# Attention units: value products of two key tiles together, and three PSUM banks in turn for the transposes

### What is the reference?

```python
rel = adj.T[None] * einsum('bnd,bmd->bnm', x @ Wq0.T, x @ Wk0.T)
rel = rel / norm(rel, axis=2)
x = layernorm(x + einsum('bnm,bmd->bnd', rel, x @ Wv0.T))
q, k, v = (x @ W + b split into 8 heads of 32 for (W, b) in ((Wq, bq), (Wk, bk), (Wv, bv)))
scores = einsum('bqhd,bkhd->bhqk', q, k) / sqrt(32) + (1 - adj) * -1e9
out = einsum('bhqk,bkhd->bqhd', softmax(scores), v).reshape(b, n, 256) @ Wo + bo
x = layernorm(x + out)
```

### Which lines change?

The value products of key tiles r - 1 and r are issued together in the odd units r of groups 1 to 6, and the even units have none. The halves and the row sums of groups 0 to 5 take banks 4, 5 and 7 in turn, in the order of their transposes; groups 6 and 7 keep a fixed bank for each. The waits for a bank name the job that had it before; ScalarE's copies of second halves get a semaphore of their own. ScalarE copies the row sums one unit earlier, ahead of that unit's first half, and VectorE takes the group's output (line 1121) after the masking and the copy of the group's first unit.

```diff
@@ -115,10 +115,47 @@
     return CUT.index(name) + 1
 
 
+def rowsums_at(g):
+
+    return 3 if g == LAST else 4
+
+
+def turn_jobs():
+
+    jobs, banks = [], []
+    for u in range(UNITS):
+        g, r = divmod(u, UPG)
+        new = [("a", u), ("b", u)] + ([("r", g - 1)] if g >= 1 and r == rowsums_at(g) else [])
+        for job in new:
+            banks.append({"a": 4, "b": 5, "r": COLS}[job[0]] if g >= LAST - 1 else (4, 5, COLS)[len(jobs) % 3])
+            jobs.append(job)
+    return jobs, banks
+
+
+TURNS, TURN_BANKS = turn_jobs()
+
+
+def turn_bank(job):
+
+    return TURN_BANKS[TURNS.index(job)]
+
+
+def turned_before(job):
+
+    n = TURNS.index(job)
+    earlier = [i for i in range(n) if TURN_BANKS[i] == TURN_BANKS[n]]
+    return TURNS[earlier[-1]] if earlier else None
+
+
 def act_copies_second(u):
 
     g, r = divmod(u, UPG)
     return r == HPG - 1
+
+
+def seconds_before(u):
+
+    return sum(act_copies_second(i) for i in range(u))
 
 
 def unit(u):
@@ -292,6 +329,7 @@
         turned_b = sem("turned_b")
         pt_a = sem("pt_a")
         pt_b = sem("pt_b")
+        pt_b_act = sem("pt_b_act")
 
         rrow_ready = sem("rrow_ready")
         rexp_ready = sem("rexp_ready")
@@ -694,14 +732,33 @@
                               start=True, stop=True)
                 last.then_inc(scores, 1)
 
+            def wait_second_copies(units):
+
+                pe.wait_ge(pt_b, 1 + units - seconds_before(units))
+                if seconds_before(units):
+                    pe.wait_ge(pt_b_act, seconds_before(units))
+
+            def wait_copied(job):
+
+                if job is None:
+                    wait_drained(("qk", 1, 2))
+                elif job[0] != "b":
+                    pe.wait_ge(pt_a if job[0] == "a" else rT_ready, 1 + job[1] + 1)
+                elif act_copies_second(job[1]):
+                    pe.wait_ge(pt_b_act, seconds_before(job[1] + 1))
+                else:
+                    pe.wait_ge(pt_b, 1 + job[1] + 1 - seconds_before(job[1]))
+
             def turn(u):
 
                 pe.wait_ge(probs, u + 1)
-                for k, (free, turned) in enumerate(((pt_a, turned_a), (pt_b, turned_b))):
-                    pe.wait_ge(free, 1 + u)
+                for k, (half, turned) in enumerate((("a", turned_a), ("b", turned_b))):
+                    wait_copied(turned_before((half, u)))
+                    if (half, u) == ("a", 1):
+                        wait_drained(("qk", 1, 3))
                     for i in range(TH):
                         t = k * TH + i
-                        last = nc.tensor.transpose(PS[:, 4 + k, i * P:(i + 1) * P],
+                        last = nc.tensor.transpose(PS[:, turn_bank((half, u)), i * P:(i + 1) * P],
                                                    nr[:, u % NRING, t * P:(t + 1) * P], ident[:])
                     last.then_inc(turned, 1)
 
@@ -711,7 +768,7 @@
                 hg = unit(g * UPG)[1]
                 if t == 0:
                     pe.wait_ge(pt_a, 1 + (g + 1) * UPG)
-                    pe.wait_ge(pt_b, 1 + (g + 1) * UPG)
+                    wait_second_copies((g + 1) * UPG)
                     pe.wait_ge(o_ready, 1 + g)
                 for j in range(HPG):
                     h = hg * HPG + j
@@ -732,7 +789,7 @@
                         else:
                             pe.wait_ge(rT_ready, 1 + LAST)
                     if t in (0, TH):
-                        pe.wait_ge(pt_b, 1 + units)
+                        wait_second_copies(units)
                     for j in range(HPG):
                         h = (HG - 1) * HPG + j
                         last = mm(PS[j * HD:(j + 1) * HD, HALF_BANK[qi], 0:P], vs[:, t, h * HD:(h + 1) * HD],
@@ -743,9 +800,12 @@
             def turn_rowsums(g):
 
                 pe.wait_ge(rexp_ready, g + 1)
-                pe.wait_ge(rT_ready, 1 + g)
+                if g < LAST - 2:
+                    wait_copied(turned_before(("r", g)))
+                else:
+                    pe.wait_ge(rT_ready, 1 + g)
                 for qi in range(QT):
-                    last = nc.tensor.transpose(PS[:, COLS, qi * P:(qi + 1) * P],
+                    last = nc.tensor.transpose(PS[:, turn_bank(("r", g)), qi * P:(qi + 1) * P],
                                                rexp[:, qi].rearrange("p j d -> p (j d)"), ident[:])
                 last.then_inc(rT_filled, 1)
 
@@ -764,6 +824,7 @@
                 whole = n < 3
                 if n == 0:
                     pe.wait_ge(wo_cut, 2)
+                    wait_copied([job for job, at in zip(TURNS, TURN_BANKS) if at == COLS and job != ("r", LAST - 2) and job != ("r", LAST - 1)][-1])
 
                 pe.wait_ge(o_cut, GROUPS // 2 + n + 1 if whole else GROUPS // 2)
                 for i, t in enumerate(range(*OUT_TILES[n])):
@@ -795,13 +856,14 @@
 
                 if u + 3 < UNITS:
                     score(u + 3)
-                if g >= 1 and r == (3 if g == LAST else 4):
+                if g >= 1 and r == rowsums_at(g):
                     if g >= LAST - 1:
 
                         pe.wait_ge(wo_drained, 1 + g - LAST + 2)
                     turn_rowsums(g - 1)
-                if 1 <= g < LAST:
-                    outputs(g - 1, r)
+                if 1 <= g < LAST and r % 2 == 1:
+                    for t in range(r - 1, r + 1):
+                        outputs(g - 1, t)
                 if g == LAST:
                     for t in ((0, 1), (2, 3), (4,), (5,), (6, 7), (), (), ())[r]:
                         outputs(g - 1, t)
@@ -913,7 +975,7 @@
 
                 act.wait_ge(rT_filled, 1 + g + 1)
                 act.wait_ge(o_ready, 1 + g)
-                act.activation(rT, PS[:, COLS, 0:GQ], ACT.Copy).then_inc(rT_ready, 1)
+                act.activation(rT, PS[:, turn_bank(("r", g)), 0:GQ], ACT.Copy).then_inc(rT_ready, 1)
 
             def last_rowsums_out(qi):
 
@@ -935,17 +997,17 @@
                 if r == 0 and g >= 2:
 
                     act.wait_ge(pv_done, 1 + g - 1)
+                if g >= 1 and r == rowsums_at(g) + 1:
+                    rowsums_out(g - 1)
                 act.wait_ge(turned_a, u + 1)
                 act.activation(pt[:, g % 2, j, 0:TH, qi * P:(qi + 1) * P],
-                               PS[:, 4].rearrange("p (t q) -> p t q", q=P), ACT.Copy).then_inc(pt_a, 1)
+                               PS[:, turn_bank(("a", u))].rearrange("p (t q) -> p t q", q=P), ACT.Copy).then_inc(pt_a, 1)
                 if act_copies_second(u):
                     act.wait_ge(turned_b, u + 1)
                     act.activation(pt[:, g % 2, j, TH:T, qi * P:(qi + 1) * P],
-                                   PS[:, 5].rearrange("p (t q) -> p t q", q=P), ACT.Copy).then_inc(pt_b, 1)
+                                   PS[:, turn_bank(("b", u))].rearrange("p (t q) -> p t q", q=P), ACT.Copy).then_inc(pt_b_act, 1)
                 if u + 2 < UNITS:
                     exps(u + 2)
-                if g >= 1 and r == (3 if g == LAST else 6):
-                    rowsums_out(g - 1)
             for qi in range(QT):
                 last_rowsums_out(qi)
 
@@ -1183,7 +1245,7 @@
             for u in range(UNITS):
                 g, r = divmod(u, UPG)
                 _, _, _, qi, j = unit(u)
-                if r == 0 and g >= 2:
+                if r == 0 and g >= LAST - 1:
                     group_out(g - 2)
                 if u + 2 < UNITS:
                     mask_scores(u + 2)
@@ -1194,7 +1256,9 @@
                 if not act_copies_second(u):
                     dve.wait_ge(turned_b, u + 1)
                     v.tensor_copy(pt[:, g % 2, j, TH:T, qi * P:(qi + 1) * P],
-                                  PS[:, 5].rearrange("p (t q) -> p t q", q=P)).then_inc(pt_b, 1)
+                                  PS[:, turn_bank(("b", u))].rearrange("p (t q) -> p t q", q=P)).then_inc(pt_b, 1)
+                if r == 0 and 2 <= g < LAST - 1:
+                    group_out(g - 2)
                 if u == 0:
                     cut(1, (3,))
                 if g == LAST and r == 5:
```

### What does the profiler show before the change?

One profiled execution on the slowest core, in us unless ns is written; L12 is line 12 of the kernel. 1 busy time (PEld: TensorE's weight loads), 2 busy tenths in 40 slices (PEclk: granted clock), 3 DMA queues, 4 the chain that ended last, 5 costly groups with the idle time before them and its releaser, 6 DMA issues.

```text
span 242.5 us, 4717 instructions; the slowest of 8 cores (239.1 to 242.5 us)
## 1 busy us (share of the span) xinstructions
PE 224.2 (92%) x1774; PEld 166.6 (69%) x1774; DVE 184.2 (76%) x322; ACT 159.8 (66%) x277; POOL 74.4 (31%) x91
## 2 busy tenths in 40 slices
PE   1499999998799999889999999999999999999992
PEld 1398888986599897566666666666666666657771
DVE  0357996469955766999789879788898878996864
ACT  2346768035490224999888888889889887886710
POOL 9000397047460750006031031050130310461262
PEclk9999999999999999999999999999999999999999
DMA  6999940000013424871010010010110100001012
GB/s 135 260 277 316 302 98 3 3 0 0 0 34 88 108 58 105 202 165 52 2 43 24 5 52 11 13 50 9 30 35 4 43 24 0 0 3 46 0 46 87
DMA packets 14501, 16.55 MB, mean 68 GB/s; under 512 B 2960, under 2 KB 11152, under 8 KB 14480
## 3 DMA queue, kind: packets, MB, share of 16 engines
q1 hardware_dynamic: 14480, 16.26, 24.9%
HBM read 8.39 MB, written 1.05 MB: 39 GB/s over the span
## 4 chain that ended last, share of the span: by engine, by line
PE 74%; DVE 9%; POOL 5%; ACT 4%; DMA 3%; issue 2%; SPq 1%; POOLq 0%; DVEq 0%
PE PS L704 25%; PE PS L544 17%; PE PS L718 13%; PE PS L692 11%; POOL QO L440 5%; DMA xTin<-in_xT 3%; PE PS L642 3%; DVE nr L1111 2%; PE PS L738 2%; DVE rel L1012 2%; ACT nr L909 1%; PE PS L564 1%; DVE rf L1020 1%; PE PS L603 1%; DVE w L999 1%
## 5 line engine op out<-in xcount | busy, mean ns | idle before, releaser
L1111 DVE CUSTOM_DVE_ANT_0 nr<-PS,negmask 128x1024 f32<-128x1024 f32 x64 | 77.9, 1218 | 6.6 <-PE PS L692 5.0
L909 ACT ACTIVATE nr<-nr,least 128x1024 f32<-128x1024 f32 x64 | 73.4, 1147 | 2.8 <-DVE least L1111 2.6
L704 PEld LDWEIGHTS PS<-ident,nr 128*128 128x128 f32 x512 | 54.8, 141 | 28.2 <-issue 24.3
L704 PE MATMUL PS<-ident,nr 128*128 128x128 f32 x512 | 70.1, 279 | 2.0 <-ACT pt L939 1.3
L939 ACT ACTIVATE pt<-PS 128x512 f32<-128x512 f32 x64 | 38.1, 595 | 16.5 <-PE PS L704 15.8
L1196 DVE COPY pt<-PS 128x512 f32<-128x512 f32 x56 | 38.6, 690 | 8.9 <-PE PS L704 8.3
L692 PE MATMUL PS<-KS,QS 128*128 128x512 f32 x128 | 45.1, 433 | 0.0
L478 POOL TENSOR_TENSOR rrow<-rowsum,minus 128x8 f32<-128x8 f32 (+1 forms) x8 | 12.5, 1562 | 89.6 <-ACT nr L909 89.6
L718 PE MATMUL PS<-pt,vs 128*32 128x256 f32 x448 | 35.2, 390 | 0.0
L867 ACT ACTIVATE rel<-rf 128x512 fp32r<-128x512 f32 x16 | 10.1, 632 | 20.9 <-DVE rf L1020 20.9
L544 PE MATMUL PS<-v0h,rel 128*128 128x256 f32 x128 | 23.8, 284 | 0.0
(11 more groups left out here) (101 smaller groups left out, 260.4 us busy)
## 6 DMA issues: line engine op xcount, KB each, us to landing
negmask<-in_adj SPq DMA_DIRECT2D x4, 1024.0 KB, 13.5
KS<-k SPq DMA_DIRECT2D x16, 128.0 KB
KS<-k SPq DMA_DIRECT2D x24, 64.0 KB, 2.0
QS<-QO SPq DMA_DIRECT2D x48, 32.0 KB, 1.9
xTin<-in_xT SPq DMA_DIRECT2D x4, 256.0 KB, 7.7
xs<-in_x SPq DMA_DIRECT2D x1, 1024.0 KB, 14.4
QS<-qlo SPq DMA_DIRECT2D x24, 32.0 KB, 1.9
out<-x SPq DMA_DIRECT2D x3, 256.0 KB, 2.2
```

Of the source, the lines that this page charges most:

```text
L704: last = nc.tensor.transpose(PS[:, 4 + k, i * P:(i + 1) * P], nr[:, u % NRING, t * P:(t + 1) * P], ident[:])
L909: act.activation(nr[:, u % NRING], nr[:, u % NRING], ACT.Exp, bias=least[:, u:u + 1], scale=-1.0, accum_out=rowsum[:, u:u + 1]).then_inc(p ...
L1111: v.tensor_tensor_reduce(out=nr[:, u % NRING], in0=PS[:, k:k + 2].rearrange("p k n -> p (k n)"), in1=negmask[:, q0 // P + qi], scale=1.0, ...
```

### What were the times without the change?

| what | us |
|---|---|
| time, median of 2 runs | 242.98 (242.63 to 243.34) |
| time of the profiled execution | 244.65 |
| its span on the slowest core, 7 | 242.5 |
| spans of all cores | 239.1 to 242.5 |
| PE, DVE, ACT, POOL busy in the span | 224.2, 184.2, 159.8, 74.4 |
| PE, DVE, ACT busy between 114 and 122 us | 8.00, 6.73, 7.31 |
| first transposes of group 0, first value products, first of group 7's transposes, at | 96.88, 113.02, 213.11 |

### What happened to the run time?

New time over old: 0.9743, so faster.

The changed kernel took 237.51 us (median of 11 runs, 236.08 to 238.15) against 243.66 us for the kernel before (median of 10), a ratio of 0.9743 with a 95% interval of 0.9719 to 0.9766: 6.15 us less. The profiled execution took 237.93 us, its span on the slowest core, 6, was 235.8 us.

A forecast was written before the change was run, and what follows sets the result against it. TensorE's order was taken to bound groups 1 to 6. Savings of 5 x 0.83 us (groups 1 to 5) and 0.4 us (group 6) made 4.5 us; likeliest time 238.5 us, range 236.5 to 241.8.

The forecast's parts named there:

- What bounds the kernel: Attention groups 1 to 6: TensorE busy 8.00 of 8.00 us, so its order sets the pace, 2.06 us a unit.
- The sum for a pair: Two units on TensorE: 0.85 + 0.55 + 0.85 + 0.64 + 1.00 = 3.89 us, for 4.12 before.
- the five terms: A pair's steps on TensorE: transposes 0.85, scores 0.55, transposes 0.85, scores 0.64, value products of two tiles 1.00 us.
- The row of 0.85 us: Profile duration of a unit's eight transposes on TensorE, counted for both units of a pair.
- The pair with the row sums: The pair of units in a group that also has the row sums: saves only 0.14 us.
- the group's term of 0.83 us: Saving in each of groups 1 to 5: 3 x 0.23 + 0.14 = 0.83 us.
- The ends: Group 0 wins nothing, VectorE's 1.73 us a unit taking over; group 6, with fixed banks, wins 0.4 us.
- The ring's part: Groups 1 to 5: three banks in turn should remove the short units' wait for copies; no separate size given.
- The other side: Uneven units delay maskings or copies; TensorE waits 0.3 us in 24 pairs, 7 us: 245.5 us; slower by over 2%: 0.05.

### Why was the prediction right, and 1.6 us too small?

The forecast was 238.5 us, a gain of 4.5 us; the time was 237.51 us, inside the range, and the gain 6.15 us. A change within 2% was held likeliest, and it was 2.6%.

**The main cause.** The gain of 6.15 us comes from half as many stretches of value products (runs of them with nothing between): 24 instead of 48 in groups 1 to 6. TensorE sets the pace of these groups; before the change it has no recorded wait there, after it a single one, of 0.24 us in group 6, so what its order costs is the time. Each stretch of value products, with 32 columns of weights, between products with 128 columns costs 0.29 us that is saved when its products join another stretch: entering it from the scores 0.09 us (0.64 against 0.55), leaving it 0.14 us (two tiles take 1.00 us, one 0.57), and 0.06 us in the transposes behind it (0.85 against 0.79). With the pairs of tiles, but one fixed bank for each half, the ratio to the kernel before was 0.982, and groups 0 to 6 won 4.1 of the 6.1 us. With the three banks in turn (the ring), but single tiles, the time was 243.31 us, a ratio of 0.998, and only group 0 won, 0.4 us. The other 1.6 us the ring wins only together with the pairs. With a single score matmul between the two tiles of each pair, and all else as in the changed kernel, the time was 245.28 us, and the gain was gone.

That the cost belongs to the change of width is read from the weight loads. From scores to transposes, both 128 wide, the load runs 0.23 us ahead of the product; at each change of width to or from the value products in these groups, load and product start together after 0.24 to 0.41 us of an idle loader (0.17 us behind row sums), even where the program has no wait. The Trainium skill has a rule that bears on it ("TensorEngine Tiling (Array Packing)", section Tiling Modes, Key Properties): changing the tiling mode drains TensorE. The trace agrees in that no weight load runs ahead across such a change; going in and out cost 0.29 us here. That it is the width and not another trait of these products is a reading of these rows; no kernel changed the width alone.

**What bounds the kernel.** The prediction said that TensorE's order sets the pace in groups 1 to 6. It does: with single tiles, the ring, which eases only the copies, left groups 2 to 5 at 16.69 us.

**The sum for a pair.** Two units were to take 3.89 us for 4.12 before, and took 3.83. Four of the five terms were met. The transposes right behind a unit's scores are the term that was mis-sized: counted at 0.85 us, they took 0.79, as their weights come early. The row of 0.85 us stood behind value products and was used for a place where none precede.

**The pair with the row sums.** It was to save only 0.14 us, and saved 0.28 (4.34 before, 4.06 after). From row sums to transposes is 0.22 us, where row sums to value products had been 0.31; here too the change of width is left out. Together this makes the group's term of 0.83 us too small: groups 2 to 5 won 1.14 us each. That is 0.31 us in four groups, 1.2 of the 1.6 us missed.

**The ends.** Group 0 was counted as nothing, because VectorE's 1.73 us a unit would take over the pace there; it won 0.38 us. VectorE did not take over: the last three steps of the group take 1.61 to 1.62 us before and after, as long as one exponential and one copy on ScalarE (1.61 us). The gain lies in the first four steps, 7.27 us instead of 7.64: a longer first one (3.00 us, with a wait of 1.3 us for bank 7) is followed by 1.37, 1.34 and 1.56 us, where the kernel before, with its waits for the copies, took 2.26 and then 1.62, 2.03 and 1.74 us. Group 1 won 0.89 us and group 6 0.29 us, for 0.83 and 0.4 forecast. In group 6 the first pair, which has the output projection in it, takes 5.82 us instead of 5.53, with a wait for VectorE's copy out of a fixed bank; the other three pairs win 0.09 to 0.29 us each.

**The ring's part.** The prediction held that one bank for each half would make the short units wait. With the pairs on fixed banks the transposes start 0.14 us after the copy out of their bank ends, and groups 2 to 5 take 15.87 instead of 15.55 us. So the wait is real and costs 0.3 us a group, but the pairs win 0.82 us a group without the ring. That this is nearly the forecast of 0.83 us for a group with it is chance: the transposes' shorter time and the row sums' shorter step were left out there, and the waits of the fixed banks take as much away.

**The other side.** Uneven units were to make maskings or copies late, at 245.5 us. With pairs that didn't happen. With the value products of four tiles at once it did: in groups 2 to 5 TensorE waited once for the exponentials (scores to transposes 1.09 us instead of 0.55), which had waited 0.36 us for VectorE's masking, the groups rose to 15.79 us and group 6 to 18.81, and the ratio to the kernel before was 0.982. It came after three short units in a row, which do not occur with pairs; with pairs an exponential waits 0.36 us for the masking too, but TensorE doesn't wait there.

**What stays open.** ScalarE's earlier copy of the row sums and VectorE's later output of a group were not tried one by one. With the earlier copy and the ring, but single tiles and VectorE's old order, the groups behind group 0 were as before to 0.01 us; with both new orders, the ring and the parted pairs, groups 2 to 5 took 16.86 us. So neither shows a gain of its own there; whether the pairs need them isn't known.

### What carries over to other kernels?

Where TensorE is the bound and alternates between full-width and narrow products, count the changes of width in the inner loop: each stretch cost 0.29 to 0.33 us here, and joining two of them saved as much as half the time of one tile's products (0.57 us). When work is joined, the steps between become shorter than the loop of the other engines allows, so the buffers on the way need slack for a short step: here a third bank won 0.33 us a group. And the joining should stop where another engine falls behind in the run of short steps (here transposes came 0.54 us late after three short units in which VectorE also had a group's output to take, 0.06 us late after three without it, one of them longer by the row sums, and not at all after one). A duration read from one place in the order of an engine holds for another place only if the same kind of work precedes it.

### What did the runs show of the hardware?

The value products of a stretch, 32 columns wide, don't slow down when they are joined: 8, 16 and 32 of them take 0.57, 1.00 and 1.86 us, which is 0.43 us for eight and 0.14 us once. Two score matmuls in a row between 128-wide neighbours take 0.55 us from start to next start; with a stretch of value products between them and one behind, they take 0.41 and 0.43 us. Weights for 128-wide transposes behind 128-wide scores are loaded 0.23 us ahead of the first product, and none are loaded ahead into or out of the 32-wide stretches of these groups.
